# Cross attention's query bias: from a product of three bias rows to the last entry of the normalised row

**Trace summary.** How to read it: one execution, slowest core, us unless ns; L and a number is a source line. 1 busy time by engine, 2 the same in 40 slices (tenths; PEclk the granted TensorE clock), 3 DMA queues, 4 the chain that set the end, 5 groups by cost and what they waited for, 6 DMA issues and landing times.

```text
span 912.4 us, 16866 instructions
## 1 busy us (share of the span) xinstructions
PE 745.0 (82%) x5880; PEld 527.9 (58%) x5880; DVE 569.2 (62%) x1193; ACT 432.3 (47%) x798; POOL 431.2 (47%) x556
## 2 busy tenths in 40 slices
PE   4487898898998898898897989898898869679920
PEld 3363546656556465465464575757578759568920
DVE  7664678878878888878888657565454143333412
ACT  0125464564655645635645466565655335224510
POOL 1101344556666586675585444435354320663045
PEclk9667789999999999989988799999998979888975
DMA  4455664675656626524425675534343546666222
GB/s 142 80 161 174 148 143 155 155 169 172 155 159 155 171 80 150 119 88 104 105 63 129 200 178 145 158 127 141 108 151 116 164 152 209 186 180 191 80 57 69
DMA packets 131255, 127.49 MB, mean 140 GB/s; under 512 B 15908, under 2 KB 108468, under 8 KB 131172
## 3 DMA queue, kind: packets, MB, share of 16 engines
q1 hardware_dynamic: 110980, 110.29, 44.1%
q0 software_dynamic: 4096, 8.40, 3.3%
q10 hardware_dynamic: 16096, 7.74, 3.0%
HBM read 77.65 MB, written 48.34 MB: 138 GB/s over the span
## 4 chain that ended last, share of the span: by engine, by line
PE 67%; DVE 14%; ACT 6%; issue 6%; DMA 3%; POOL 2%; ACTq 1%; another core or an unknown queue 1%; SPq 0%; DVEq 0%; POOLq 0%
PE small L662 11%; PE small L593 7%; PE sums L512 7%; DVE max_a L1173 6%; PE big L348 4%; PE big L499 4%; PE small L579 4%; PE big L349 3%; PE big L350 3%; PE sums L348 3%; PE big L475 2%; PE sums L349 2%; PE sums L350 2%; PE sums L362 2%; PE small L660 2%
## 5 line engine op out<-in xcount | busy, mean ns | idle before, releaser
L1173 DVE TENSOR_REDUCE max_a<-big 128x4 f32<-128x1024 f32 x112 | 132.9, 1216 | 57.3 <-PE big L475 57.3
L864 ACT ACTIVATE probs<-big 128x1024 f32<-128x1024 f32 x111 | 107.6, 1029 | 48.8 <-PE big L499 47.5
L1612 POOL DMA_INDIRECT fold_gh<-y_dram,y_slots x64 | 64.8, 1012 | 99.2 <-DMA y_dram<-key_or_y 62.1
L1602 POOL DMA_INDIRECT xs_dram<-xn,slots x64 | 64.6, 1009 | 67.0 <-DVE slots L1334 49.4
L512 PE MATMUL sums<-probs,v_cols 128*32 128x256 f32 x1024 | 84.2, 402 | 12.9 <-DVE max_a L1173 7.7
L1554 POOL TENSOR_TENSOR a_lo<-buffer,a_hi 128x1024 fp32r<-128x1024 f32 x16 | 37.8, 2362 | 108.4 <-ACT a_hi L815 108.4
L1569 POOL TENSOR_TENSOR buffer<-buffer,max_b 128x1024 f32<-128x1024 f32 x32 | 60.8, 1901 | 45.8 <-DVE max_b L1254 45.7
L662 PE MATMUL small<-setup_or_hidden 128*128 128x128 f32 x544 | 81.3, 294 | 0.0
L1400 DVE TENSOR_TENSOR fold_gh<-small,fold_gh 128x256 fp32r<-128x256 f32 x46 | 19.5, 423 | 84.4 <-ACT fold_gh L916 61.9
L662 PEld LDWEIGHTS small<-setup_or_hidden 128*128 128x128 f32 x544 | 68.1, 197 | 4.7
L1577 POOL TENSOR_TENSOR buffer<-buffer,rec_b 128x1024 f32<-128x1024 f32 x32 | 61.0, 1907 | 9.0 <-DVE rec_b L1270 9.0
(11 more groups left out here) (293 smaller groups left out, 1922.6 us busy)
## 6 DMA issues: line engine op xcount, KB each, us to landing
fold_gh<-w_dram SPq DMA_DIRECT2D x21, 512.0 KB
setup_or_hidden<-w SPq DMA_DIRECT2D x34, 258.0 KB
buffer<-a_all SPq DMA_DIRECT2D x16, 512.0 KB, 3.6
buffer<-u_all SPq DMA_DIRECT2D x16, 512.0 KB, 6.1
u_all<-buffer SPq DMA_DIRECT2D x30, 256.0 KB, 3.2
parts_dram<-parts SPq DMA_DIRECT2D x32, 192.0 KB, 2.4
q_stack<-parts_dram SPq DMA_DIRECT2D x32, 192.0 KB, 4.7
k_stack<-parts_dram SPq DMA_DIRECT2D x32, 192.0 KB, 5.3
```

The source lines that it names most:

```text
L864: eng.activation(probs[u % NPROB][:, :, :].rearrange("p h s -> p (h s)"), big.at("key", b, u)[:, :], ACT.Exp, scale=SCALE_A).then_inc(sem[ ...
L1173: eng.tensor_reduce(max_a[:, m, h0:h0 + 4].rearrange("p (a half) -> p half a", half=2), big.at("max", b, u)[:, :].rearrange("p (half a t) ...
L1602: eng.indirect_dma_start(xs_dram[GROUP_OF[b]], bass.IndirectOffsetOnAxis(ap=slots[:, b, at:at + 1], axis=0), xn3[b % 2][:, m, :], None, bo ...
L1612: eng.indirect_dma_start(yb[b % 2][:, at, :], None, y_dram[GROUP_OF[b]], bass.IndirectOffsetOnAxis(ap=y_slots[:, b, at:at + 1], axis=0), b ...
```

**Timings so far.**

- three runs, us: 894.15, 894.45, 906.2
- median, us: 894.45
- span of the profiled execution, us: 912.4
- mean granted TensorE clock in it: 0.896
- busy: TensorE matmul (PE): 745.0 us, 82%
- busy: VectorE (DVE): 569.2 us, 62%
- busy: ScalarE (ACT): 432.3 us, 47%
- busy: GpSimd (POOL): 431.2 us, 47%
- moved by DMA: 127.49 MB, mean 140 GB/s

**Task.**

```python
def _layernorm(x, axis=-1, eps=1e-05):
    m = jnp.mean(x, axis=axis, keepdims=True)
    v = jnp.var(x, axis=axis, keepdims=True)
    return (x - m) / jnp.sqrt(v + eps)
...
    q = (query @ Wq.T + bq).reshape(b, -1, H, DK).transpose(0, 2, 1, 3)
    k = (key @ Wk.T + bk).reshape(b, -1, H, DK).transpose(0, 2, 1, 3)
    scores = jnp.einsum('bhqd,bhkd->bhqk', q, k) / jnp.sqrt(jnp.float32(DK))
```

**Change tried.** The last entry of each normalised row is no longer computed: it stays 1, set once at the start, and ScalarE writes the other 127 entries only. Because the 128 entries add up to zero, the weights' last column can be taken off from the other 127, and its place is free for the bias: VectorE subtracts column 127 of `fxq` from the others and then writes `bq` into it (`query_side`), ahead of the folding. The folded weights, and with them A, so hold the query bias, and `cross_scores` has only its three passes. Everything that made, stored, loaded and multiplied the bias rows goes: the second half of `vectors`, `rows`, `keep_rows`, three stores, one load for each batch, four matmuls for each batch. The diff, cut to its core:

```diff
         def fold(k, left, right):
             pe.wait_ge("xk_xq" if k < 2 else "xv_xo", 32)
+            pe.wait_ge("query_side", 2)
...
         def vectors():
-            pe.wait_ge("spread", 4)
+            pe.wait_ge("spread", 2)
+            pe.wait_ge("query_side", 2)
             ps = small.take(pe, "vec")
-            for k, (w, bias) in enumerate(((fxq, 1), (fxk, 0))):
-                for q in range(NPAIR):
-                    last = eng.matmul(ps[0:NX, k * D:(k + 1) * D], spread[bias][:, q * NX:(q + 1) * NX], w[:, q, :],
-                                      start=(q == 0), stop=(q == NPAIR - 1))
+            for q in range(NPAIR):
+                last = eng.matmul(ps[0:NX, 0:D], spread[:, q * NX:(q + 1) * NX], fxq[:, q, :],
+                                  start=(q == 0), stop=(q == NPAIR - 1))
             last.then_inc(sem["vec_ps"], 1)
             pe.wait_ge("vec_rows", 1)
...
-        def rows():
...
         def turn_x2(b):
...
+            pe.wait_ge("const_query", 1)
             pe.wait_ge("xn2", b + 1)
...
             pe.wait_ge("a_lo", b + 1)
-            pe.wait_ge("r_in", 16 * (b + 1))
             ps = for_scores(b, m)
-            r_rows = slice(b % 2 * HALF, b % 2 * HALF + NPIECE)
             for k in range(2):
                 cols = slice(k * 512, (k + 1) * 512)
-                eng.matmul(ps[:, cols], ones_b[r_rows, :], r_t[r_rows, cols], start=True, stop=False)
                 last = three_passes(ps[:, cols], x2t_hi[:, m * P:(m + 1) * P], x2t_lo[:, m * P:(m + 1) * P],
-                                    a_hi[:, cols], a_lo[:, cols], start=False)
+                                    a_hi[:, cols], a_lo[:, cols])
...
             if j == -4:
                 vectors()
-                rows()
...
         def apply_x2(b):
...
-            apply_b(x2, xn2, 0, b, "xn2")
+            apply_b(x2, xn2, 0, b, "xn2", D - 1)
...
-            eng.memset(ones_col[:, :], 1.0).then_inc(sem["const_v"], 1)
+            eng.memset(xn2[:, :, D - 1:D], 1.0).then_inc(sem["const_query"], 1)
...
+        def query_side():
...
+            ve.wait_ge("xk_xq", 32)
+            eng.tensor_tensor(fxq[:, :, 0:D - 1], fxq[:, :, 0:D - 1],
+                              fxq[:, :, D - 1:D].to_broadcast([P, NPAIR, D - 1]), ALU.subtract).then_inc(
+                sem["query_side"], 1)
+            ve.wait_ge("xb", 16)
+            ve.wait_ge("query_side", 1)
+            eng.tensor_copy(fxq[:, :, D - 1], xb[:, 0, :]).then_inc(sem["query_side"], 1)
...
         def spread_biases():
...
-            ve.wait_ge("spread", 2)
-            eng.tensor_tensor(bqk[:, :, :], spread[0][:, 0:NPAIR * NX].rearrange("p (q h) -> p q h", h=NX),
-                              xb[:, 1, :].unsqueeze(2).to_broadcast([P, NPAIR, NX]), ALU.mult).then_inc(sem["bias_step"], 1)
-            ve.wait_ge("bias_step", 1)
-            eng.tensor_reduce(bqk_sum[:, :], bqk[:, :, :].rearrange("p q h -> p h q"), AX.X,
-                              ALU.add).then_inc(sem["bqk_sum"], 1)
...
-        def keep_rows():
...
             if j == -4:
+                query_side()
                 split_wqk()
                 spread_biases()
                 keep_fold(0)
...
                 keep_vectors()
-                keep_rows()
...
-            for k in range(2):
-                eng.memset(spread[k][:, :], 0.0).then_inc(sem["const_p"], 1)
+            eng.memset(spread[:, :], 0.0).then_inc(sem["const_p"], 1)
...
-            sp.wait_ge("r_out", 16 * NPIECE)
-            sp.wait_ge("xs_ps", 2 * (b - 1))
-            sp.wait_ge("r_in", 16 * b)
-            eng.dma_start(r_t[b % 2 * HALF:b % 2 * HALF + NPIECE, :], r_all[:, b, :]).then_inc(sem["r_in"], 16)
...
-            if j == -4:
-                sp.wait_ge("r_parts", 4)
-                for k in range(NPIECE):
-                    eng.dma_start(r_all[k].rearrange("b (h t) -> h b t", t=T2),
-                                  r_parts[:, k, :].rearrange("h (b t) -> h b t", b=NB)).then_inc(sem["r_out"], 16)
```

More of the change, by code:

```diff
@@ L65 @@
 EVENTS = (
-    "const_p const_v const_k_ones const_ones const_ident_b fold_ps fold_hi fold_lo spread vec_ps vec_rows turn_vec_ps "
-    "wqk_split ctx_split b2_parts vecs bqk_sum beta_ps beta r_ps r_rows r_parts bv_cols ubias_ps ubias key_ps key_kept val_ps val_dve "
+    "const_p const_v const_k_ones const_ones const_ident_b query_side const_query fold_ps fold_hi fold_lo spread vec_ps vec_rows turn_vec_ps "
+    "wqk_split ctx_split b2_parts vecs bv_cols ubias_ps ubias key_ps key_kept val_ps val_dve "
     "tri estride "
@@ L84 @@
 LOADS = (
-    "wqk xk_xq xb ctx xv_xo wv_wo bo_wr_b2 w1 w1_out b2_out r_out a_out_0 a_out_1 u_out_0 u_out_1 x parts_out stacks_0 stacks_1 max_rows a_in r_in "
+    "wqk xk_xq xb ctx xv_xo wv_wo bo_wr_b2 w1 w1_out b2_out a_out_0 a_out_1 u_out_0 u_out_1 x parts_out stacks_0 stacks_1 max_rows a_in "
     "mask_in u_in scatter zero tile_0 tile_1 tile_2 tile_3 late_0 late_1 late_2 late_3 y_out_0 y_out_1 gather_0 gather_1 out "
@@ L263, in program @@
     xb = sb("xb_sb", [P, 3, NPAIR])
-    spread = [sb(f"spread_{n}", [P, NPAIR * (NX + 2)]) for n in ("bq", "bk")]
-    bqk, bqk_sum, ones_col = sb("bqk", [P, NPAIR, NX]), sb("bqk_sum", [P, NX]), sb("ones_col", [P, 1])
-    vec_rows, vecs, beta = probs[2][0:NX, 0, :].rearrange("p (k d) -> p k d", k=2), sb("vecs", [P, 2, NX]), sb("beta", [NX, 1])
+    spread = sb("spread_bk", [P, NPAIR * (NX + 2)])
+    vec_rows, vecs = probs[2][0:NX, 0, 0:D], sb("vecs", [P, NX])
     key_or_y = sb("key_or_y", [P, 1024])
@@ L377, in vectors @@
         def vectors():
-            pe.wait_ge("spread", 4)
+            pe.wait_ge("spread", 2)
+            pe.wait_ge("query_side", 2)
             ps = small.take(pe, "vec")
-            for k, (w, bias) in enumerate(((fxq, 1), (fxk, 0))):
-                for q in range(NPAIR):
-                    last = eng.matmul(ps[0:NX, k * D:(k + 1) * D], spread[bias][:, q * NX:(q + 1) * NX], w[:, q, :],
-                                      start=(q == 0), stop=(q == NPAIR - 1))
+            for q in range(NPAIR):
+                last = eng.matmul(ps[0:NX, 0:D], spread[:, q * NX:(q + 1) * NX], fxq[:, q, :],
+                                  start=(q == 0), stop=(q == NPAIR - 1))
             last.then_inc(sem["vec_ps"], 1)
             pe.wait_ge("vec_rows", 1)
-            pe.wait_ge("const_p", 5)
+            pe.wait_ge("const_p", 2)
             ps = small.take(pe, "turn_vec")
-            for k in range(2):
-                last = eng.transpose(ps[:, k * NX:(k + 1) * NX], vec_rows[:, k, :], ident[0:NX, 0:NX])
-            last.then_inc(sem["turn_vec_ps"], 1)
-        def rows():
[L393 to L400, removed]
+            eng.transpose(ps[:, 0:NX], vec_rows, ident[0:NX, 0:NX]).then_inc(sem["turn_vec_ps"], 1)
         def value_bias():
@@ L642, in rank @@
             pe.wait_ge("const_ones", 2)
-            pe.wait_ge("const_p", 7)
+            pe.wait_ge("const_p", 6)
             pe.wait_ge("chosen", b + 1)
@@ L775, in key_keep @@
                     ps[:, k * GB * T2:(k + 1) * GB * T2].rearrange("p (b t) -> p b t", t=T2), ACT.Identity,
-                    bias=vecs[:, 0, h:h + 1])
+                    bias=vecs[:, h:h + 1])
             last.then_inc(sem["key_kept"], 1)
@@ L787, in apply_a, with apply_b @@
             last.then_inc(sem["xn"], 1)
-        def apply_b(src, dst, k, b, event):
+        def apply_b(src, dst, k, b, event, width=D):
             ac.wait_ge(f"rstd_{k + 2}", 4 * b + 4)
             for m in range(ST):
-                last = eng.activation(dst[:, m, :], src[:, m, :], ACT.Identity, bias=shift_b[:, k, m:m + 1],
-                                      scale=rstd_b[:, k, m:m + 1])
+                last = eng.activation(dst[:, m, 0:width], src[:, m, 0:width], ACT.Identity,
+                                      bias=shift_b[:, k, m:m + 1], scale=rstd_b[:, k, m:m + 1])
             last.then_inc(sem[event], 1)
@@ L838, in keep_v @@
                 return
-            ac.wait_ge("const_v", 9)
+            ac.wait_ge("const_v", 8)
             ac.wait_ge("pv", 8 * b)
@@ L1090, in keep_vectors @@
             ve.wait_ge("vec_ps", 1)
-            eng.tensor_copy(vec_rows[:, :, :].rearrange("h k d -> h (k d)"), small.at("vec")[0:NX, 0:2 * D]).then_inc(
-                sem["vec_rows"], 1)
+            eng.tensor_copy(vec_rows, small.at("vec")[0:NX, 0:D]).then_inc(sem["vec_rows"], 1)
             ve.wait_ge("turn_vec_ps", 1)
-            eng.tensor_copy(vecs[:, :, :].rearrange("p k h -> p (k h)"), small.at("turn_vec")[:, 0:2 * NX]).then_inc(
-                sem["vecs"], 1)
-        def keep_rows():
[L1098 to L1112, removed]
+            eng.tensor_copy(vecs[:, :], small.at("turn_vec")[:, 0:NX]).then_inc(sem["vecs"], 1)
         def keep_value_bias():
```

24 lines of the change are left out of this document (8 added, 16 removed).

**Estimate beforehand.** TensorE was taken to bound the kernel (busy 82%, 67% of the chain of waits). Scores' 30.1 us plus setup's 6.6 gave 36.7, taken from the median 894.45: 858, range 850 to 880 (the forecast's own 850 to 868).

**Outcome.** Change in run time: -3.2%.

The changed kernel takes 870.76 us (median, 867.84 to 874.08) where the kernel before took 899.85 in the same comparison (894.15 to 906.2): ratio 0.968 [0.961, 0.976], faster. Medians are of all runs, ratios of the fast ones alone (within 1.5% of the fastest of their kernel); where the two part, the text goes by the ratio. The forecast was 858, in a range from 850 to 880; about 29 us came of the 36.7 that the sum gave. Its two prices, setup and a batch's scores, came out to a few tenths of a microsecond in the trace. In the middle of the run most of the gain was taken back, by a collision of VectorE with GpSimd that the prediction had not named and by the low clock, which it had as a rival.

The account below looks back on a forecast made before the run.

Parts of the forecast that it names:

- setup: Before the first batch: bias-row work goes, subtraction is added, `xt_lo` starts at 22.3 instead of 28.86; gain 6.6 us.
- a batch's scores: Cross attention's scores without bias products: gain 1.04 us in the first half, 0.84 in the second.
- the copy of the vectors: In setup, VectorE's copy ahead of `xt_lo`, predicted to start at 20.15 us.
- 1.88 us a batch, 30.1 us for 16 batches: TensorE's gain in cross attention's scores from removing four bias products a batch, taken for every batch.
- Where the stall goes: After the scores: VectorE's wait falls from 1.43 to 0.59 us, so all of the 1.88 is passed on.
- 0.20 us as the price of a type change: In the scores: the float32r pass behind a bfloat16 matmul takes 0.43 instead of 0.23 us.
- Only the columns come back: Rival for the scores: removed matmuls give only their columns, 14.7 us, sum 21.3, time 873; chance 0.15.
- VectorE becomes the bound: Rival: VectorE's 0.59 us left after the scores is used up, up to 13.4 us lost, 871; chance 0.12.
- The clock turns it round: Rival: low clock through the scores costs 4.8 us a batch; chance 0.08 in some batches, 0.05 in most.
- The waits before it stay as they are: Argument against the clock rival: waits ahead of the scores' removed dense work do not change; no size given.

Follow-up runs that it names:

- e2: The changed kernel with 64 bfloat16 products of three rows of zeros put back, leaving setup's part of the change; 892.40 us, ratio 0.995.
- e5: The kernel before with a wait added, so GpSimd's scaling of cross probabilities starts only behind VectorE's small comparison; 895.00 us, ratio 0.998.
- e4: The changed kernel with one added wait: GpSimd's scaling of cross probabilities starts only behind VectorE's comparison of the batch before; 860.90 us, ratio 0.961.
- e8: The changed kernel with the added wait of GpSimd on VectorE's comparison, run once more; 863.01 us, ratio 0.960.
- e3: The changed kernel with 64 products of three rows of zeros put back in float32r, so no type changes; median 907.72 us, ratio 1.004.
- e6: The changed kernel with 64 bfloat16 products of zeros put back, of 128 rows instead of three; 876.81 us, ratio 0.976.
- e1: The kernel before without its 64 bias products, query bias left out, setup and bias-row transfers kept; 870.14 us, ratio 0.969.

**Why the prediction was right, and where it was not.**

- **The sign, the range and the bulk of the sum** held. The forecast's own range, 850 to 868, did not: 871 lies in the part that the rivals added, and that it does so is luck, since neither rival came as written. TensorE's stretches between starts gave the price of a product well: 1.84 a batch measured, 1.88 predicted.
- **Setup** held: 6.4 us in the trace, 6.6 predicted, and e2's 4.4 (1 to 8) does not speak against it. The subtraction cost 1.11 where 1.22 was taken, the folding's first half 2.10 where it was 1.73; the copy of the vectors so came 0.46 late, and the way from there to `xt_lo` was 0.27 shorter (1.88 against 2.15).
- **The term that was mis-sized** is "1.88 us a batch, 30.1 us for 16 batches". It measured 21.5 to 24 us between e2 and the changed kernel, and it failed in the step headed "Where the stall goes": that followed only VectorE's waits after the scores, and so took each step's low level and VectorE's work ahead of the scores to stay as they were. Within a kind of step the gain was 1.7; the kinds changed. The five middle steps gained 1.3 of 9.4 us. From self attention's transposes to line 558 they became 0.9 us longer on average (9.50 to 10.42), with more comparisons blocked by GpSimd; from line 558 to the step's end they became 1.2 shorter (9.11 to 7.94) instead of 1.8, with more of the scores at the low level. With the wait on both sides (e5 against e4 and e8) the same two stretches gain 0.5 and 1.4, 1.9 together.
- **The reading of 0.20 us as the price of a type change is refuted** by e3 and e6. The number was right, since few rows and bfloat16 came together before, in the bias products and in line 499, and so did 128 rows and float32r; what brings the price is a change in the number of rows, and the type behind it sets its size.
- **Only the columns come back** (873) lands near the time, for another reason: where the clock is high the passes of the changed kernel take 0.23 but for the one behind line 480, as the prediction had it, and e1 gives the products some 27 us, not 14.7.
- **VectorE becomes the bound** (871) names the time and the engine, but not the place: the wait that it was to use up is still 0.67 us. VectorE lost time ahead of it, above all at an instruction that grew from 0.19 to 1.95 us.
- **The clock turns it round** came in part: in 16 of the 20 steps 0 to 9 the low level stood at the transposes ahead of the scores, in 5 of 20 before, and in the middle steps with a fast comparison the first half ran at 0.43 a pass. In the kernel before such a step is 1.9 us longer than one of the short kind (34.8 against 32.9), not 4.8, and it turned nothing round. "The waits before it stay as they are" did not keep the clock from moving.
- **Left open**: why the low level comes to the router's matmuls, and stays up to the scores, more often in the changed kernel. The 0.41 us by which the router's matmuls are then longer go with the slow comparisons (in all ten of them, and in none of the ten other middle steps), but no run held the clock and moved only the start. Nor is it shown why the short kind of step vanishes from the kernel before when the wait is added (e5).

**What to carry to other kernels.**

A term "so much a step, times the steps" holds only where what stands around it stays as it is: after a step has become shorter, sort the steps by where the low clock lies before their lengths are compared, and look in the timeline for pairs of instructions on VectorE and GpSimd that start within some 0.03 us of each other, since here their order decided whether a 0.19 us instruction took ten times as long. Where the small one is on the path, let the large one wait for it by a semaphore. And when two properties always change together in the rows, the price may be measured rightly and named wrongly; only an edit that moves one alone tells them apart.

**What was not expected of the hardware.**

- A product of three rows costs more than one of 128: with 64 of them in bfloat16 the kernel takes 892.40 us, and 876.81 with 128 rows (e2, e6). In the chain the difference is 0.20 us at the pass behind it and about 0.09 at a product behind a pass (0.32 against 0.23), close to the weight loads of these types (181 and 91 ns).
- A VectorE comparison of 32 elements takes 0.19 or 1.95 us by a difference of 0.03 us in the start of a 1.90 us instruction on GpSimd.
- Taking 64 of these products out of a kernel bound by TensorE moved it some 27 us (e1); the five middle steps nevertheless stayed near 170 us until a wait was added to a third engine.
